# A graph-attention kernel: the last 16 edge tiles of each edge stage as two chunks of eight

**Profile.** One profiled execution on the slowest core, in us unless ns is written; L12 is line 12 of the kernel. 1 busy time (PEld: TensorE's weight loads), 2 busy tenths in 40 slices (PEclk: granted clock), 3 DMA queues, 4 the chain that ended last, 5 costly groups with the idle time before them and its releaser, 6 DMA issues. The chain is left out here.

```text
span 3542.4 us, 82319 instructions
## 1 busy us (share of the span) xinstructions
PE 3015.2 (85%) x22671; PEld 2267.9 (64%) x22671; DVE 2544.1 (72%) x8331; ACT 2297.3 (65%) x8890; POOL 2128.5 (60%) x2224
## 2 busy tenths in 40 slices
PE   7399999999999874999966499999898989864998
PEld 5266666666666553899954266666666666534998
DVE  6288787888787775344455488888888888784777
ACT  3277676777676632444423389989898888863665
POOL 3577777777777256566631677777777777262000
PEclk9599998999899855999988699999999999956999
DMA  7655555555555266322258555555555555242222
GB/s 182 135 142 136 133 142 135 135 143 134 136 141 129 57 210 177 103 78 78 78 164 230 134 145 144 148 139 141 141 146 140 139 140 139 66 156 79 68 68 66
DMA packets 534216, 460.40 MB, mean 130 GB/s; under 512 B 315117, under 2 KB 457059, under 8 KB 533790
## 3 DMA queue, kind: packets, MB, share of 16 engines
q0 software_dynamic: 90400, 250.88, 25.6%
q1 hardware_dynamic: 442429, 204.60, 23.1%
q10 hardware_dynamic: 960, 0.01, 0.0%
HBM read 378.47 MB, written 76.70 MB: 128 GB/s over the span
## 5 line engine op out<-in xcount | busy, mean ns | idle before, releaser
L902 POOL DMA_INDIRECT e1g<-rows,srcE x832 | 832.3, 1000 | 264.8 <-issue 251.6
L1169 DVE TENSOR_TENSOR acc<-acc,ps 128x384 f32 x1664 | 902.4, 542 | 117.1 <-PE ps L1194 78.5
L902 POOL DMA_INDIRECT e0g<-rows,srcE x832 | 810.2, 974 | 260.8 <-issue 249.9
L1181 ACT ACTIVATE e1msg<-e1g,e1wt 128x32 f32<-128x32 f32 x4160 | 904.0, 306 | 48.4 <-PE ps L1194 43.9
L1181 ACT ACTIVATE e0msg<-e0g,e0wd 128x64 f32<-128x64 f32 x2704 | 688.6, 334 | 79.4 <-PE ps L1194 64.5
L1193 PE MATMUL ps<-e1onehot,e1msg 128*128 128x128 f32 x3328 | 591.8, 302 | 70.9 <-DVE e1msg L1143 35.5
L1193 PE MATMUL ps<-e0onehot,e0msg 128*128 128x128 f32 x3328 | 632.0, 316 | 7.8 <-issue 2.1
L1193 PEld LDWEIGHTS ps<-e1onehot,e1msg 128*128 128x128 f32 x3328 | 452.0, 197 | 177.8 <-DVE acc L1169 102.6
L1193 PEld LDWEIGHTS ps<-e0onehot,e0msg 128*128 128x128 f32 x3328 | 470.9, 205 | 120.0 <-issue 67.2
L1194 PE MATMUL ps<-e0onehot,e0wt 128*4 128x128 f32 x1664 | 337.0, 286 | 0.0
L1194 PE MATMUL ps<-e1onehot,e1wt 128*8 128x128 f32 x1664 | 333.3, 283 | 0.0
(11 more groups left out here) (346 smaller groups left out, 4756.9 us busy)
## 6 DMA issues: line engine op xcount, KB each, us to landing
e0relrow<-rel_rows SPq DMA_DIRECT2D x52, 512.0 KB
e1relrow<-rel_rows SPq DMA_DIRECT2D x52, 512.0 KB
ex_xs<-xs SPq DMA_DIRECT2D x56, 257.0 KB, 2.8
e0g<-rows,srcE POOLq DMA_INDIRECT x832
e0edw<-edst SPq DMA_DIRECT2D x832, 3.0 KB
e1g<-rows,srcE POOLq DMA_INDIRECT x832
e1edw<-edst SPq DMA_DIRECT2D x832, 6.0 KB
t_ya<-yab SPq DMA_DIRECT2D x24, 512.0 KB, 6.9
```

Of the source, the lines that this page charges most:

```text
L902: nc.gpsimd.indirect_dma_start(g[:, u, j, :], None, k.rows, bass.IndirectOffsetOnAxis(ap=row, axis=0),).then_inc(S(f"gathered{u}"), 16)
L1169: nc.vector.tensor_tensor(window, window, aggr[j % NSLOT], ALU.add).then_inc(S("added"), 1)
L1181: last = nc.scalar.activation(msg[:, j % NSLOT, h * DH:(h + 1) * DH], g[:, u, j, h * DH:(h + 1) * DH], ACT.Copy, scale=weight(u, j)[:, h, :])
```

**Starting point.**

| | us |
|---|---|
| median of 3 runs | 3535.73 (3533.96 to 3537.95) |
| profiled execution | 3544.5 |
| its span | 3542.4 |
| busy: PE, DVE, ScalarE, POOL | 3015.2, 2544.1, 2297.3, 2128.5 |
| first edge stage, first gather to last add | 113.9 to 1218.3 |
| second edge stage, first gather to last add | 1958.3 to 3090.4 |

**Computes.**

```python
def _L1_gnn_ref(feat, src, dst, W, attn_l, attn_r):
    ft = (feat @ W).reshape(n, H, D)
    a1 = jnp.einsum('nhd,hd->nh', ft, attn_l)
    a2 = jnp.einsum('nhd,hd->nh', ft, attn_r)
    e = jax.nn.leaky_relu(a1[src] + a2[dst], negative_slope=ALPHA)
    m = jax.ops.segment_max(e, dst, num_segments=n)
    ex = jnp.exp(e - m[dst])
    s = jax.ops.segment_sum(ex, dst, num_segments=n)
    alpha = ex / s[dst]
    msg = ft[src] * alpha[:, :, None]
    out = jax.ops.segment_sum(msg, dst, num_segments=n)
    return jax.nn.elu(out.reshape(n, H * D))
```

**Patch.** In both edge stages the chunk sizes become 51 times 16 and then twice eight, 53 chunks in all. Offsets and semaphore counts follow from the lists `SIZES` and `STARTS`; all buffers of a chunk are used to its own width. A chunk of eight runs two steps of the schedule after each tile. Which tiles' messages ScalarE makes is listed anew for a chunk of eight (6 of 8 in the first layer, 5 of 8 in the second). Where the width changes, a memset puts new end marks into `psBack`.

```diff
-CHUNKS = TILES // CH
+SIZES = [CH] * (TILES // CH - 1) + [CH // 2] * 2
+STARTS = [sum(SIZES[:c]) for c in range(len(SIZES))]
+CHUNKS = len(SIZES)
...
-ACT_TILES = ([0, 2, 3, 4, 5, 6, 7, 8, 9, 10, 11, 12, 15], [1, 2, 4, 5, 7, 9, 10, 11, 12, 15])
+ACT_TILES = ({CH: [0, 2, 3, 4, 5, 6, 7, 8, 9, 10, 11, 12, 15], CH // 2: [0, 1, 2, 4, 5, 6]},
+             {CH: [1, 2, 4, 5, 7, 9, 10, 11, 12, 15], CH // 2: [0, 1, 3, 4, 6]})
...
-                    for j in range(CH):
-                        row = k.srcE[:, c * CH + j:c * CH + j + 1].bitcast(U32)
+                    for j in range(SIZES[c]):
+                        row = k.srcE[:, STARTS[c] + j:STARTS[c] + j + 1].bitcast(U32)
...
-                    scan(scan1[:, :], pen[:, u, :], psX, -BIG, ALU.add, ALU.max).then_inc(S("scan1"), 1)
+                    scan(scan1[0:r, :], pen[0:r, u, :], psX[0:r, :], -BIG, ALU.add, ALU.max).then_inc(S("scan1"), 1)
...
                 def meet():
                     dve.wait_ge(S("back"), n)
-                    nc.vector.tensor_copy(hj(later[:, :]), flat(back[:, :])[:, :, 1:CH + 1]).then_inc(S("later"), 1)
+                    if following != size:
+                        ends = flat(psBack[:, 0:H * (following + 1)])[:, :, following:following + 1]
+                        nc.vector.memset(ends, -BIG).then_inc(S("relaid"), 1)
+                    nc.vector.tensor_copy(hj(later[:, 0:r]), flat(back[:, 0:r + H])[:, :, 1:size + 1]).then_inc(S("later"), 1)
...
+            def steps_after(j, size):
+
+                return range(j * CH // size, (j + 1) * CH // size)
...
-                    for j in range(CH):
+                    for j in range(SIZES[c]):
                         dve_tile(dve, c, i, u, j, at0, following)
-                        scores_after("dve", lambda *x: dve_scores(dve, *x), following, second, j)
-                    dve.wait_ge(S("added"), c * CH + (CH + NSLOT))
+                        for v in steps_after(j, SIZES[c]):
+                            scores_after("dve", lambda *x: dve_scores(dve, *x), following, second, v)
+                    dve.wait_ge(S("added"), STARTS[c] + (SIZES[c] + NSLOT))
                     dve.sem_inc(S("chunk_done"), 1)
```

More of the change, by code:

```diff
@@ L872, in edges @@
         FLAT = H * (CH + 1)
-        cpen = k.sb(t + "cpen", [1, FLAT + 1])
+        cpens = {n: k.sb(t + f"cpen{n}", [1, H * (n + 1) + 1]) for n in sorted(set(SIZES))}
         carry = k.sb(t + "carry", [1, FLAT])
@@ L906, in gathered @@
             def gathered(eng, c, i, u):
-                eng.wait_ge(S(f"gathered{u}"), i * (16 * CH) + 16 * CH)
+                eng.wait_ge(S(f"gathered{u}"), sum(16 * SIZES[d] for d in range(u, c + 1, RING)))
             @block.sync
@@ L913, in load @@
                     _, at0 = nc.values_load_multi_w_load_instructions(
-                        k.n0[0:1, bass.ds(c * CH, CH)], engines=[ENGINE.SP], min_val=0, max_val=N - 1,
+                        k.n0[0:1, bass.ds(STARTS[c], SIZES[c])], engines=[ENGINE.SP], min_val=0, max_val=N - 1,
                         skip_runtime_bounds_check_because="destinations are nodes, clamped at zero on the chip")
-                    rows = c * CH
+                    rows, size = STARTS[c], SIZES[c]
                     if used:
@@ L921, in load @@
                     sem = S(f"loaded{u}")
-                    sp.dma_start(relrow[:, u, :].rearrange("p (o n) -> p o n", o=1),
-                                 k.reld[bass.ds(rows, CH), :].rearrange("(o t) e -> o (t e)", o=1).rearrange("(z o) n -> z o n", z=1).to_broadcast([P, 1, CH * P])).then_inc(sem, 16)
+                    sp.dma_start(relrow[:, u, 0:size * P].rearrange("p (o n) -> p o n", o=1),
+                                 k.reld[bass.ds(rows, size), :].rearrange("(o t) e -> o (t e)", o=1).rearrange("(z o) n -> z o n", z=1).to_broadcast([P, 1, size * P])).then_inc(sem, 16)
                     for h in range(H):
-                        sp.dma_start(pen[h * CH:(h + 1) * CH, u, :], k.seg[bass.ds(rows, CH), :]).then_inc(sem, 16)
-                        sp.dma_start(penr[h * CH:(h + 1) * CH, u, :], k.segr[bass.ds(rows, CH), :]).then_inc(sem, 16)
-                    for j in range(CH):
+                        sp.dma_start(pen[h * size:(h + 1) * size, u, :], k.seg[bass.ds(rows, size), :]).then_inc(sem, 16)
+                        sp.dma_start(penr[h * size:(h + 1) * size, u, :], k.segr[bass.ds(rows, size), :]).then_inc(sem, 16)
+                    for j in range(size):
                         sp.dma_start(edw[:, u, j, :], k.edst[bass.ds(at0[j], P), :]).then_inc(sem, 16)
@@ L931, in _, with loaded @@
                     load(c, c // RING, c % RING, used=c >= RING)
-            LOADS = 16 * (1 + 2 * H + CH)
-            def loaded(eng, i, u):
-                eng.wait_ge(S(f"loaded{u}"), i * LOADS + LOADS)
+            def loaded(eng, c, u):
+                eng.wait_ge(S(f"loaded{u}"), sum(16 * (1 + 2 * H + SIZES[d]) for d in range(u, c + 1, RING)))
             def act_scores(act, c, i, u):
-                n = c + 1
+                n, size = c + 1, SIZES[c]
+                r = H * size
+                cpen, tiles = cpens[size], bass.ds(STARTS[c], size)
                 def first():
@@ L977, in turn @@
                     hold("esrc")
-                    nc.tensor.transpose(psX, esrc[:, :], k.ident[:, :]).then_inc(S("esrc_t"), 1)
+                    nc.tensor.transpose(psX[0:r, :], esrc[:, 0:r], k.ident[:, :]).then_inc(S("esrc_t"), 1)
                 def last_row():
                     hold("scan1")
-                    nc.tensor.transpose(flat(psFwd)[:, :, 1:CH + 1], scan1[:, P - 1:P], k.ident[0:R, 0:R]).then_inc(S("last_ps"), 1)
+                    nc.tensor.transpose(flat(psFwd[:, 0:r + H])[:, :, 1:size + 1], scan1[0:r, P - 1:P], k.ident[0:r, 0:r]).then_inc(S("last_ps"), 1)
                 def column():
                     hold("brought")
-                    nc.tensor.matmul(psCol, brought[:, :], k.ones[0:1, :], start=True, stop=True).then_inc(S("col"), 1)
+                    nc.tensor.matmul(psCol[0:r, :], brought[:, 0:r], k.ones[0:1, :], start=True, stop=True).then_inc(S("col"), 1)
                 def expand(x):
                     pe.wait_ge(S("pt"), n)
-                    for j in range(x * CH // 4, (x + 1) * CH // 4):
+                    for j in range(x * size // 4, (x + 1) * size // 4):
                         for part in range(3):
@@ L1040, in carries @@
                     dve.wait_ge(S("carried"), n)
-                    scan(carry[:, :], cpen[:, 0:FLAT], psFwd, -BIG, ALU.add, ALU.max).then_inc(S("carry"), 1)
+                    scan(carry[:, 0:r + H], cpen[:, 0:r + H], psFwd[:, 0:r + H], -BIG, ALU.add, ALU.max).then_inc(S("carry"), 1)
                 def bring():
                     dve.wait_ge(S("carry"), n)
-                    nc.vector.tensor_copy(hj(brought[:, :]), flat(carry[:, :])[:, :, 0:CH]).then_inc(S("brought"), 1)
+                    nc.vector.tensor_copy(hj(brought[:, 0:r]), flat(carry[:, 0:r + H])[:, :, 0:size]).then_inc(S("brought"), 1)
@@ L1054, in scan_3 @@
                 def scan_3():
                     dve.wait_ge(S("scan2"), n)
-                    scan(scan3[:, ::-1], penr[:, u, ::-1], scan2[:, ::-1], -BIG, ALU.add, ALU.max).then_inc(S("scan3"), 1)
+                    scan(scan3[0:r, ::-1], penr[0:r, u, ::-1], scan2[0:r, ::-1], -BIG, ALU.add, ALU.max).then_inc(S("scan3"), 1)
                 def backward():
                     dve.wait_ge(S("first_ps"), n)
-                    scan(back[:, ::-1], cpen[:, FLAT:0:-1], psBack[:, ::-1], -BIG, ALU.add, ALU.max).then_inc(S("back"), 1)
+                    if c and size != SIZES[c - 1]:
+                        dve.wait_ge(S("relaid"), 1)
@@ L1063, in meet @@
+                    scan(back[:, r + H - 1::-1], cpen[:, r + H:0:-1], psBack[:, r + H - 1::-1], -BIG, ALU.add, ALU.max).then_inc(S("back"), 1)
                 def meet():
                     dve.wait_ge(S("back"), n)
-                    nc.vector.tensor_copy(hj(later[:, :]), flat(back[:, :])[:, :, 1:CH + 1]).then_inc(S("later"), 1)
+                    if following != size:
+                        ends = flat(psBack[:, 0:H * (following + 1)])[:, :, following:following + 1]
+                        nc.vector.memset(ends, -BIG).then_inc(S("relaid"), 1)
@@ L1067, in scan_4 @@
+                    nc.vector.tensor_copy(hj(later[:, 0:r]), flat(back[:, 0:r + H])[:, :, 1:size + 1]).then_inc(S("later"), 1)
                 def scan_4():
                     dve.wait_ge(S("col2"), n)
-                    scan(scan4[:, ::-1], penr[:, u, ::-1], scan2[:, ::-1], psCol2, ALU.add, ALU.max).then_inc(S("scan4"), 1)
+                    scan(scan4[0:r, ::-1], penr[0:r, u, ::-1], scan2[0:r, ::-1], psCol2[0:r, :], ALU.add, ALU.max).then_inc(S("scan4"), 1)
                 def sum_0():
@@ L1095, in weights @@
                     if layer == 0:
-                        dist = k.distE[:, bass.ds(c * CH, CH)].rearrange("p (z j) -> p z j", z=1).to_broadcast([P, H, CH])
```

(80 more changed lines are left out.)

67 lines of the change are left out of this document (35 added, 32 removed).

**Effect.** The kernel needs nearly the same time, 0.26% more.

The changed kernel took 3546.59 us (median of 9 runs, 3541.34 to 3551.85) against 3535.40 for the kernel before (9 runs, 3531.24 to 3542.80). The ratio is 1.0026, with a 95% interval of 1.0017 to 1.0036: 9.2 us slower (6.0 to 12.7). The profiled execution took 3551.85 us, its span 3550.1.

The account below looks back on a forecast made before the run. POOL paces both edge stages until the last gather, then DVE, ScalarE and PE in turn. Added work and waits less the wait given back make 6.0 and 3.7 us, about 10 us slower: 3546 us, range 3539 to 3556.

Parts of the forecast that it names:

- The queue is not shortened: End of each edge stage: 36 tiles remain after the score step reading the last chunk's rows; the split removes only their wait.
- The wait given back: Last gather's DMA wait in each stage: about 1.0 us removed in the first, 2.4 in the second, plus perhaps 0.5 clock dip.
- The added score set and chunk start: Last stretch of each stage: one more set of score steps, 4.1 and 3.7 us, plus 1.4 a stage for the chunk start.
- Two steps to a tile: Score steps of the last chunk: PE and DVE keep half the lead between linked steps, estimated 1.5 us of waits a stage.
- The sum: Both edge stages: 6.0 us slower in the first and 3.7 in the second, together about 10 us slower, 3546 us.
- The rival of the prediction: Second stage: ScalarE's messages pace it, hiding DVE's added steps; waits given back cover the rest: 3536 us; within 0.2% chance 0.30.

**Why the prediction was right, and which terms were off.**

**The outcome and its cause.** The prediction said about 10 us slower, 3546 us; measured were 3546.59 us, a ratio to the kernel before of 1.0026 (1.0017 to 1.0036), 9.2 us slower. The main cause is the placing of the last chunk's score steps two to a tile at the end of each stage. Done alone, in the kernel before with no work added, it cost 9.5 us (ratio 1.0027, 1.0015 to 1.0038). With one chunk of eight at each end of the stage, so the same number of chunks and the same last chunk of eight but its steps one to a tile, 1.1 us were left (1.0003, 0.9993 to 1.0013). So the total came out as forecast, but the cause that decides is a term that the prediction put at 3.0 of its 9.7 us; that the sum held all the same is luck.

**The queue is not shortened: right.** The prediction held that 36 tiles stay behind the score step that first reads the gathered rows of chunk 51, with the split and without it, and that an earlier gather gives back only a wait. (By the schedule they are 35: that step follows tile 12 of chunk 49, counted from zero, so three tiles of it are left and not four. They are 35 in both kernels, so nothing hangs on it.) Without the last eight gathers the kernel became 7.4 us faster (0.9979, 0.9970 to 0.9988), not the 20 us that eight tiles of 1.28 us in two stages would be if the end followed the gather. In the trace of the change that step has no idle time before it any more, nor has the same step of the new chunk 52.

**The wait given back: too small.** The prediction took 1.0 us in the first stage and 2.9 in the second, 0.5 of it for the clock dip behind the wait, from the single profile of before, and said that this is all an earlier gather can give back; the run without those gathers says 7.4 for both as an upper bound. In the profile of before the step waited 0.88 us for the gather in the first stage; in three other executions of that stage, the same up to there, it waited 2.71, 2.72 and 2.99. In one of them PE idled 2.58 us there, its granted clock stood at 0.50 (1.2 GHz) until 1185 us, and the two chunks around the wait took 44.25 us against 36.99 in the profile that the prediction was read from. A wait near the end has to be priced with the slow matmuls behind it, and from more than one execution. The page "TensorE: Matmul & The Clock Gate" of the Trainium skill says, in its part on the clock gate, that the half-rate clock is the default state and that activity releases it; this trace agrees, with 0.50 behind the idle stretch and 1.00 from 1185 us, when PE had been busy since 1173.

**The added score set and chunk start: a little too large.** The prediction summed 4.1 and 3.7 us for the sets and 1.4 a stage for the start, 10.6 in all. Two of its readings are off: 19.37 less the wait of 0.88 is 18.5, not 18.3, and the "about 20" of the second stage stands in no row (chunk 49 less its wait of 2.97 is 19.1, chunk 50 19.6, which would make that set about 3). The kernel with a chunk of eight at each end has set and start and, if all of it came back, the return of the wait; the one without the last gathers has the return alone. Their difference is 1.1 + 7.4 = 8.5 us. This is a difference of two means with some 3.5 us on each; the kernel with the chunk of eight at each end also moves all chunk borders by eight tiles, and its second stage still waited 1.84 us for a gather. So the 8.5 is an estimate, and 10.6 is not excluded. Whether a set costs its DVE time stays open, too: with 16 additions of 0.22 us put into the last chunk of the kernel before, its length stayed at 14.21 and 16.32 us in the profile, but the timed runs were 4.2 us slower (1.1 to 7.4), where the additions of both stages make 7.0 by their durations and 3.0 by the rise of DVE's busy time.

**Two steps to a tile: much too small, and the term that decides.** The prediction estimated 1.5 us of waits a stage, 3.0 in all. The change against the kernel with a chunk of eight at each end, whose steps stand one to a tile, is 1.0026 to 1.0003, 0.23% or 8.1 us. The trace shows what came with it: with half the tiles between linked steps PE waited 1.27 us for a scan in the first stage and 0.59 us for a DVE copy in the second, and ran at the 0.50 clock behind that. ScalarE stood 6.36 and 3.97 us for the last DVE step of the chain (3.44 and none with the steps spread), but PE's next instructions had no idle time before them. The last 16 tiles kept PE busy for 21.19 and 20.12 us, where half of the 16 that carry the steps spread, plus the last eight, make 14.27 and 14.66; PE's idle time in them was 2.3 and 0.9 us against 1.1 and 1.9. So in this execution nearly all of the added length was spent in slow matmuls, which the prediction's term of waits didn't hold. With the steps spread, the last eight tiles of the first stage took 6.94 us, in the change 10.73; and the eight tiles that carry the steps took 12.72, where half of the 16 that carry them spread is 8.5. (Half of those 16 tiles hold only half a set of steps; a whole one would add up to 1.4 us to the 8.5, half of 16.95 less the 14.21 of a chunk without one.)

**The sum.** The measured parts are -7.4 + 8.5 + 8.1 = 9.2 us; those of the prediction were -3.9 + 10.6 + 3.0 = 9.7. Each of the measured parts is a difference between runs, so that they must add up to the total; the check from outside is the kernel before with the steps two to a tile alone, 9.5 against 8.1. By these parts the total was right by luck: the wait given back and the cost of two steps to a tile were both taken too small, and they have opposite signs.

**The clock in the change: its share stays open.** In the profile of the change the clock fell to 0.50 for about 13 and 10 us in the last two chunks. Ten matmuls added on PE in the first chunk of eight, to keep it busy, held the clock at 1.00 throughout, yet the last 16 tiles took 19.46 and 19.82 us and the kernel stayed at 1.0025 (1.0015 to 1.0035). Against 15.4 and 16.6 with the steps spread (half of the 16 tiles' 16.95 and 17.65, plus the last chunk's 6.94 and 7.74) that is 4.0 and 3.2 us more, but 3.07 us of each is the added matmuls' own time. So the slow matmuls may be the price, with the added ones costing as much as they gave back, or the waits may be, with the slow matmuls running in time that would have been waited out. For the second stage two executions of the same program text speak for the waits: with the clock at 0.50 for about 10 us the last two chunks took 21.05 us and PE idled 0.9, and in the kernel with the change in that stage alone, at 0.50 for about 3.4, they took 20.48 us and PE idled 3.0. For the first stage no run separates the two. What is shown is that the placing costs the time; how much of it goes through the clock stays open.

**The rival of the prediction.** Its way to no slowdown was that ScalarE's messages pace the second stage and hide DVE's added steps. Counted from the stage's last gather, the profile of the change has 1.2 us more in the second stage against 7.8 in the first, but the 7.8 shrinks to 2.6 to 3.0 against two other executions of the unchanged first stage, so it doesn't lean that way either. With the change in the second stage alone the kernel took 1.0011 (1.0000 to 1.0022) of the time before, 3.9 us more, so this is not settled.

**What to carry to other kernels.**

Before splitting the last batch to shorten a tail, count what lies between the first reader of the late data and the end: here 35 tiles behind chunk 51's first reader in either case, so that a transfer 10 us earlier could give back only a wait and the slow matmuls behind it. If the split batch has a chain of linked steps across engines, keep the distance between links in tiles of work; halving it cost 9.5 us with no work added, and keeping it left 1.1 us of the split's cost (2.5 faster to 4.6 slower). Price a wait near the end from several executions, since the slow clock behind it can cost more than the wait.

**What the runs showed of the hardware.**

The granted clock's low stretches were longer than the idle times before them: after an idle time of 2.58 us PE ran at 0.50 until 1185 us, though it was busy all of the time from 1173 (the first edge stage of the kernel with the change in the second alone). In the second edge stage of the change the clock was 0.61 in chunk 51 and 1.00 in chunk 52 in one execution. In the kernel with the change in the second stage alone, whose second stage is the same, these two chunks read:

```profile
3063.89:3074.38 10.49, 8.88 (x59) 6.10 (x58) 9.57 (x35) 7.46 (x36) 0.00 (x0) 1.00 0.00 0
3074.38:3084.37 9.99, 8.61 (x45) 5.32 (x44) 6.16 (x16) 6.01 (x29) 0.00 (x0) 0.83 0.01 2
```

So where the dip falls varies between executions, while the two chunks together took 21.05 and 20.48 us.
